# Causal mask of attention scores: from a TensorE matmul to a VectorE addition in the score bank

### What does this kernel compute?

```python
latent_kv = x @ w_kv_down
k, v = split(latent_kv @ w_kv_up)        # 16 heads of 64
q = x @ w_q
att = einsum('bqhd,bkhd->bhqk', q, k) * 64 ** -0.5
att = where(causal, att, -inf)
y = einsum('bhqk,bkhd->bqhd', softmax(att), v)
x = layernorm(x + y @ w_out)
x = layernorm(x + top-2 of 8 experts(x))
```

### What does the change do?

The mask matmul is gone from the score. VectorE adds a mask tile, transposed to match, to the diagonal tile or tiles in the score bank, and the exponential of such a unit waits for that addition (`masked`) in place of the score. A unit with two diagonal tiles gets one addition over both. The addition for unit n+1 stands at the start of VectorE's step n; where a step has a batch of four maxima, those for units n+2 and n+3 stand ahead of its third and fourth. The fp16 identity, still used late in the kernel, moves into memory that is reused.

```diff
+def on_diagonal(n):
+    c, parts = UNITS[n % NU]
+    return any(kb >= TPC * c for kb, _ in parts)
+def masked_up_to(n):
+    pairs, i = divmod(n + 1, UB)
+    return pairs * MASKED + sum(on_diagonal(m) for m in range(i))
+MASKED = sum(on_diagonal(n) for n in range(UB))
...
-                    if kb >= c * TPC:
-                        nc.tensor.matmul(part[:, 0:P], mask_qk[:, CH - P:CH], ident16[:, :], start=False, stop=False)
                     last = nc.tensor.matmul(part, ops[h][0:KB, KBS, keys], ops[h][0:KB, QB, qs], start=False, stop=True)
...
-            def exp(n, u):
+            def exp(n, u, m):
                 width = unit(n)[3]
                 wait(act, pv_done, u + (n - RING + 1))
-                act.wait_ge(scores, u + (n + 1))
+                if on_diagonal(n):
+                    act.wait_ge(masked, m + masked_up_to(n))
+                else:
+                    act.wait_ge(scores, u + (n + 1))
                 nc.scalar.activation(prob[:, n % RING, 0:width], score_bank[n % 2][:, 0:width], ACT.Exp).then_inc(exps, 1)
...
+            def mask_score(n, u, end):
+                if not (0 <= n < end and on_diagonal(n)):
+                    return
+                _, _, parts, _ = unit(n)
+                if len(parts) == 1:
+                    tile, mask = score_bank[n % 2][:, parts[0][2]:parts[0][2] + P], mask_kq[:, :]
+                else:
+                    tile = score_bank[n % 2][:, :].rearrange("p (v c) -> p v c", c=P)[:, 0:TPC:TPC - 1, :]
+                    mask = mask_kq[:, :].rearrange("p (o c) -> p o c", o=1).broadcast_to([P, 2, P])
+                dve.wait_ge(scores, u + (n + 1))
+                nc.vector.tensor_tensor(tile, tile, mask, ALU.add).then_inc(masked, 1)
...
+                ahead = first + 1
                 for i, row in enumerate(defer(rows)):
                     n = first + i
+                    if ahead <= n + 1:
+                        mask_score(n + 1, u, end)
+                        ahead = n + 2
...
+                        if w[0] == "max" and not is_first(w) and w[4] % BATCH >= 2:
+                            mask_score(n + w[4] % BATCH, u, end)
+                            ahead = n + w[4] % BATCH + 1
...
+            nc.gpsimd.affine_select(out=mask_kq[:, :], in_=fill[:, 0, :], pattern=[[1, P]], compare_op=ALU.is_ge,
+                                    fill=NEG, base=0, channel_multiplier=-1)
```

More of the change, by code:

```diff
@@ L287, in block_kernel @@
         ident = sb("ident", [P, P])
-        ident16 = sb("ident16", [P, P], F16)
+        mask_kq = sb("mask_kq", [P, P], BF16)
         wide_max = sb("wide_max", [P, NT + CH // 2])
@@ L323, in block_kernel @@
         logit, comb, comb_ws, rank = carve(NT, EXPERTS), carve(NT, EXPERTS), carve(NT, EXPERTS), carve(EXPERTS)
+        ident16 = carve(P // 2).bitcast(F16)
         comb16 = carve(NT * EXPERTS).bitcast(F16).rearrange("p (s t e) -> p s t e", s=2, e=EXPERTS)
@@ L359, in block_kernel @@
         exps = sem("exps")
+        masked = sem("masked")
         lo_dve, lo_pool = sem("lo_dve"), sem("lo_pool")
@@ L832, in do_work @@
                         .then_inc(w_loaded, DMA)
-            def exp(n, u):
+            def exp(n, u, m):
                 width = unit(n)[3]
                 wait(act, pv_done, u + (n - RING + 1))
-                act.wait_ge(scores, u + (n + 1))
+                if on_diagonal(n):
+                    act.wait_ge(masked, m + masked_up_to(n))
+                else:
+                    act.wait_ge(scores, u + (n + 1))
                 nc.scalar.activation(prob[:, n % RING, 0:width], score_bank[n % 2][:, 0:width], ACT.Exp).then_inc(exps, 1)
             def steps_of(p, rows, first, end):
-                u, k = base(act, p, UB), base(act, p, BODY_N)
+                u, k, m = base(act, p, UB), base(act, p, BODY_N), base(act, p, MASKED)
                 whole = [base(act, p, n) for n in BODY_BANK]
@@ L856, in steps_of @@
                     if n + 1 < end:
-                        exp(n + 1, u)
+                        exp(n + 1, u, m)
                     if end == UB and n == NU + 1:
@@ L1056, in steps_of @@
                         w = item.work
-                        ahead = w[0] in ("max", "row") and not is_first(w) and (w[1] == 0 or n >= UB)
-                        do_work(s, k, whole, item, p + 1 if ahead else p)
+                        if w[0] == "max" and not is_first(w) and w[4] % BATCH >= 2:
+                            mask_score(n + w[4] % BATCH, u, end)
+                            ahead = n + w[4] % BATCH + 1
+                        for_next = w[0] in ("max", "row") and not is_first(w) and (w[1] == 0 or n >= UB)
+                        do_work(s, k, whole, item, p + 1 if for_next else p)
                     if closes(n - LAG - 1, end):
@@ L1137, in per_tile @@
                 return ap.rearrange("p (t o) -> p t o", o=1).broadcast_to(wide)
+            nc.vector.tensor_copy(ident16[:, :], ident[:, :])
             rank_bc = rank[:, :].rearrange("p (o e) -> p o e", o=1).broadcast_to(wide)
@@ L1270, in _ @@
             pool.wait_ge(consts, 1)
[L1271 to L1274, removed]
+            nc.gpsimd.affine_select(out=ident[:, :], in_=fill[:, 1, :], pattern=[[-1, P]], compare_op=ALU.is_equal,
+                                    fill=0.0, base=0, channel_multiplier=1).then_inc(consts, 2)
+            nc.gpsimd.affine_select(out=mask_kq[:, :], in_=fill[:, 0, :], pattern=[[1, P]], compare_op=ALU.is_ge,
+                                    fill=NEG, base=0, channel_multiplier=-1)
             nc.gpsimd.memset(mask_qk[:, 0:CH - P], 0.0)
```

### What does the profiler show before the change?

The page is one execution under the profiler, slowest core; times in us unless marked ns, Lnnn a source line. Parts: engine busy times, 40 slices in busy tenths (PEclk is TensorE's granted clock), DMA queues, the critical chain, the costliest instruction groups (busy, mean ns, idle before and its releaser), DMA issues.

```text
span 802.8 us, 27816 instructions
## 1 busy us (share of the span) xinstructions
PE 773.0 (96%) x11373; PEld 507.9 (63%) x11373; DVE 601.2 (75%) x1556; ACT 469.3 (58%) x811; POOL 620.5 (77%) x632
## 2 busy tenths in 40 slices
PE   6899999999999999999999999999999999879996
PEld 2255666566656665666566656665666678757774
DVE  4878787878787878787868786878687723787887
ACT  4346666665666566666665666666666683235552
POOL 6678898889889898899799879988999994123443
PEclk9699999999999999999999999999999999999999
DMA  4620404040404040404040404130412400000000
GB/s 145 132 64 2 94 2 104 2 94 2 104 2 93 3 103 3 93 6 100 2 94 18 88 2 94 29 77 2 94 41 67 122 3 2 2 2 2 15 14 27
DMA packets 18796, 39.00 MB, mean 49 GB/s; under 512 B 2720, under 2 KB 10304, under 8 KB 18560
## 3 DMA queue, kind: packets, MB, share of 16 engines
q1 hardware_dynamic: 16624, 35.68, 20.0%
q10 hardware_dynamic: 2064, 1.70, 0.7%
HBM read 5.53 MB, written 1.05 MB: 8 GB/s over the span
## 4 chain that ended last, share of the span: by engine, by line
PE 73%; issue 11%; POOL 8%; DVE 2%; DMA 1%; POOLq 0%; ACT 0%; DVEq 0%; ACTq 0%
PE bank L591 14%; PE bank L588 14%; PE bank L607 10%; PE bank L542 10%; PE bank L608 8%; PE bank L618 8%; POOL prob_lo L1329 4%; POOL prob_lo L1309 4%; PE bank L490 2%; PE bank L491 2%; PE bank L492 2%; PE bank L590 2%; PE bank L553 2%; DVE part_max L1005 1%; DMA ops<-max_rows 1%
## 5 line engine op out<-in xcount | busy, mean ns | idle before, releaser
L1309 POOL TENSOR_TENSOR prob_lo<-prob 128x512 f16<-128x512 f32 (+1 forms) x576 | 556.5, 993 | 73.4 <-ACT prob L838 70.8
L838 ACT ACTIVATE prob<-bank 128x512 f32<-128x512 f32 (+1 forms) x576 | 329.0, 573 | 229.6 <-PE bank L591 218.0
L1005 DVE TENSOR_REDUCE part_max<-bank 128x1 f32<-128x512 f32 x384 | 238.2, 683 | 51.2 <-PE bank L542 49.5
L588 PE MATMUL bank<-ops 128*128 128x512 f16 (+3 forms) x640 | 222.1, 347 | 0.2 <-DMA ops<-max_rows 0.2
L591 PE MATMUL bank<-ops 96*128 96x512 f16 (+3 forms) x640 | 220.7, 350 | 0.0
L607 PEld LDWEIGHTS bank<-v_ext,prob 128*128 128x128 bf16 x2176 | 167.4, 99 | 80.1 <-issue 34.0
L607 PE MATMUL bank<-v_ext,prob 128*128 128x65 f16 x2176 | 212.6, 193 | 0.7 <-ACT prob L838 0.7
L608 PE MATMUL bank<-v_ext,prob 128*128 128x64 f16 x2176 | 211.4, 194 | 0.0
L608 PEld LDWEIGHTS bank<-v_ext,prob 128*128 128x128 bf16 x2176 | 156.4, 97 | 34.6
L618 PE MATMUL bank<-v_ext,prob_lo 128*128 128x65 f16 x2176 | 159.6, 193 | 0.9 <-POOL prob_lo L1309 0.8
L1002 DVE CUSTOM_DVE_ANT_0 bank<-bank,wide_max 128x128 f32<-128x128 f32 (+3 forms) x256 | 118.0, 523 | 14.9 <-PE bank L542 13.2
(11 more groups left out here) (165 smaller groups left out, 1170.1 us busy)
## 6 DMA issues: line engine op xcount, KB each, us to landing
ops<-pair_qk SPq DMA_DIRECT2D x62, 256.0 KB, 4.4
ops<-pair_qk SPq DMA_DIRECT2D x15, 512.0 KB, 4.6
w2T<-pair_qk SPq DMA_DIRECT2D x8, 256.0 KB, 5.6
w1T<-pair_qk SPq DMA_DIRECT2D x7, 256.0 KB, 5.9
w_cur<-w_all ACTq DMA_DIRECT2D x7, 192.0 KB, 4.7
x_sb<-in_L_attn_x_dram SPq DMA_DIRECT2D x4, 256.0 KB, 4.6
oT<-in_L_attn_w_kv_up_dram SPq DMA_DIRECT2D x1, 1024.0 KB, 8.3
ops<-pair_qk SPq DMA_DIRECT2D x8, 128.0 KB, 2.9
```

Of the source, the lines that this page charges most:

```text
L588: nc.tensor.matmul(part, ops[h][:, KA, keys], ops[h][:, QA, qs], start=True, stop=False)
L838: nc.scalar.activation(prob[:, n % RING, 0:width], score_bank[n % 2][:, 0:width], ACT.Exp).then_inc(exps, 1)
L1005: ins = nc.vector.tensor_reduce(part_max[:, t, g:g + 1], src[:, 0:n], AX.X, ALU.max)
L1309: nc.gpsimd.tensor_tensor(prob_lo[:, n % RING, 0:width], src, hi_of(src), ALU.subtract).then_inc(lo_pool, 1)
```

### How long did it take before?

| | before |
|---|---|
| time, median of 3 | 806.23 us |
| the profiled execution's own time | 804.53 us |
| its span | 802.8 us |
| granted TensorE clock, mean | 0.989 |
| PE matmul busy | 773.0 us (96%) |
| VectorE busy | 601.2 us (75%) |
| ScalarE busy | 469.3 us (58%) |
| GpSimd busy | 620.5 us (77%) |
| chain that ended last | PE 73%, issue 11%, GpSimd 8%, VectorE 2% |

### What did the forecast say?

TensorE was taken to bound the attention stage. Per head, a 1.5 us slip against 0.5 us of usable saving netted near +1 us, +15 us in all, discounted to +5 us: 811 us, range 798 to 822.

### Did it help?

Run time went up by 4.6%.

The kernel with the change takes 842.34 us (median of four runs, 841.82 to 844.84), against 806.14 us before: a ratio of 1.0457, with a 95% interval of 1.043 to 1.0483. It is 36 us slower.

The account below looks back on a forecast made before the run.

Parts of the forecast that it names:

- the sign: Whole kernel: slower with chance 0.60, faster 0.28, within 0.2% 0.12.
- TensorE bounds the stage, and the 256 mask matmuls are worth 14 us: Attention stage: TensorE is the limit; removing matmuls of 0.06 us each saves about 14 us, 0.9 us per head.
- The additions cost 0.25 us and 0.42 us, about 58 us in all: VectorE: 192 added operations, 0.25 us for 128 columns and 0.42 us for 256, estimated from a normalisation.
- 0.35 to 0.5 us: Between a score and its exponential: the delay added, which v work or maxima should hide in units 7 to 9, 18 to 20.
- In units 33 to 38: Six masked units, VectorE nearly full: score 37 about 1 us late, slip about 1.5 us by the score at 204.97.
- Units 7 to 9 and 18 to 20 have v work or maxima between their scores: Those units: a batch of maxima or v work between scores should hide the added 0.35 to 0.5 us.
- the rest of the head brings 0.5 us: Ahead of units 33 to 38: about 0.5 of the 0.9 us removed per head counts against the slip.
- The sum of +15 us: All heads: net near +1 us per head, +15 us in all, if every delay holds.
- discounted to +5: Whole kernel: +15 us cut to +5 us, because estimated lengths and PE's slack could absorb part.
- The other side: If VectorE waits little for score 33 and masks cost nearer 0.2 us: stalls 0.3 us per head, near 797 us.

### Why was the prediction wrong?

The forecast was 811 us, between 798 and 822, for a kernel of 806 us; the change took 842.34. It had the sign right (slower, with a chance of 0.60) and a loss of 5 us in place of 36.

A head is computed in 36 units, each one bank of scores; units 0 to 2, 7 to 9, 18 to 20 and 33 to 35 have a tile on the diagonal. Every third step VectorE also reduces a batch of four maxima for the next head and so frees four work banks that TensorE fills again; subtractions for projections and transposes free the same banks.

The main cause: VectorE carries out its instructions in order, and the mask additions, some of them placed between the maxima, wait for scores that TensorE writes later. VectorE stands still for 54.6 us in front of its 192 additions, the maxima and subtractions behind them release their work banks late, and TensorE, which has no slack there, stops for a bank. To show it, the masks were left out of the scores and 192 reductions of nearly the same length (323 ns against 340) put in the additions' places in VectorE's order, with no exponential waiting for them. With the reductions waiting for nothing the kernel took 804.89 us; with each waiting for its score, as the additions do, 841.47. The full change took 842.34. The ledger, in medians of kernels that were timed beside the kernel before at 805.3 to 806.1 us: the missing matmuls bring 9.4 us (with no mask at all, 796.41 against 805.78), VectorE's added work costs 8.5 us, the wait for the scores 36.6 us, and the exponentials' wait 0.9 us on top of these, no more than the noise. What the exponentials' wait would cost without VectorE's stops was not run and stays open.

Point by point:

- *TensorE bounds the stage, and the 256 mask matmuls are worth 14 us.* The mechanism held, the size was somewhat too large. With no mask at all the stage was 12 us shorter and the kernel 9.4 us faster. A missing matmul shortened its interval between scores by 0.05 to 0.06 us, except in the intervals behind unit 1 and, in odd heads, unit 34, which hold a batch of maxima and got no shorter. "Wait — 56ns, not 53.3ns?" in the page "TensorE: Matmul & The Clock Gate" of the Trainium skill gives 56 ns from one matmul of 128 columns to the next at the full clock; the 0.05 to 0.06 us of these traces, at a granted clock of 0.99 to 1.00 in the stage, agree.
- *The additions cost 0.25 us and 0.42 us, about 58 us in all.* Close: 65.2 us of records, with 0.43 us for 256 columns and 0.30 us for 128, and 0.34 and 0.20 us from the start of one to the start of the next instruction. The forecast also gave 0.35 to 0.5 us as what an addition puts between score and exponential; that figure has no row behind it.
- *In units 33 to 38, VectorE waits for score 33, its later work slides, score 37 comes late behind the exponential of unit 35, and by score 40 the slip is about 1.5 us per head.* VectorE's rows came almost as forecast: in one head the batch began at 206.38 us in place of 196.56, a shift of 9.82 us; so shifted, the forecast puts the end of the mask of unit 35 at 212.3 us, and it ended at 212.07. The size held too: over heads 2 to 14 the time from score 33 to score 40 grew by 1.42 us on average. The way from there to TensorE was mostly another one, so the agreement in size is partly luck. Counted from score 33, score 35 already came 0.68 us late on average, because a matmul for the maxima before it waited for a work bank, and in the kernel whose reductions wait for the scores but hold up no exponential the same stretch still grew by 1.14 us. Only the other 0.28 us needs the way through the exponentials.
- *Units 7 to 9 and 18 to 20 have v work or maxima between their scores, which hide the addition, so the rest of the head brings 0.5 us.* This step failed, and it is the main one. From score 4 to score 33 a head lost 1.07 us on average, which is 1.6 us on the wrong side and, times 15 heads, 24 us. The forecast asked only whether the exponential would be in time for the score bank. It did not ask what else stood in VectorE's order behind the mask. Ahead of unit 18 the mask stands before the fourth maximum of step 15, three steps ahead of its score; VectorE waits about 1.2 us there in even heads, and TensorE's next batch finds its fourth work bank taken (+1.10 us from score 19 to 20). It is the same stop of VectorE that the forecast had followed for unit 33, left out one trio earlier. Behind units 7 to 9 the v work did not hide the additions but was held up with them: the next batch of maxima waited for its subtraction (+0.50 us in even heads, +0.27 in odd ones, from score 10 to 11). With the masks ahead of a batch's fourth maximum moved behind it, the loss from score 4 to 33 fell to 0.40 us and the kernel took 822.46 us.
- *The sum of +15 us is discounted to +5, as TensorE's slack could absorb part of it.* This failed too. The sum of the rows had given +15 us, and no row showed slack to set against it. The discount cost 10 us and the rest of the head 24 us, together 3 us more than the distance from 811 to 842.
- *The other side: if VectorE waits little, 797 us.* With the mask behind the fourth maximum VectorE still waited 32.8 us and the kernel took 822.46 us, so 797 us was out of reach for this placement too. Even with no wait for scores, additions replaced by reductions that wait for nothing took 804.89 us.

"Engine vs sequencer instructions" in "PSUM — Partial Sum Buffer" of the Trainium skill says that VectorE's queue is strict FIFO. The rows agree: a maximum whose matmul had ended at 230.5 us started only at 233.12, behind the addition that waited 1.27 us.

### What carries over to other kernels?

Before an operation with a wait goes into the stream of an in-order engine, write down what stands behind it and who waits for that. Here the operations alone cost 8.5 us and their wait 36.6 us, because the engine freed buffers late that the bounding engine needed. Where the placement is free, put the wait behind work that is ready: moving three of the twelve masks of a head behind a maximum gave 20 us back. Use one test for every insertion, not only where the engine is fullest: when the producer's signal comes, and when the engine gets there. And when a row-by-row trace of a stretch gives a number, a discount needs a row of its own.

### What did the runs show of the hardware?

A VectorE addition of a mask (128 or 256 fp32 columns in place in PSUM, the mask in SBUF) took 340 ns on average here. An addition over as many columns with both inputs in SBUF, and its output in SBUF too, took 593 ns, and single ones up to 2.2 us, while GpSimd was reading SBUF for most of the time (632.5 us busy): 589 against 295 ns for 128 columns, 602 against 430 ns for 256. GpSimd's own subtraction went from 995 ns on average, in the kernel without masks, to 1013 ns. A VectorE reduction with one SBUF input, at the same places, took 323 ns, and GpSimd's subtraction was not slowed (993 ns before the change). "Who interferes with whom" in "SBUF — State Buffer" of the Trainium skill states that a VectorE instruction with two SBUF inputs contends with a GpSimd instruction that reads SBUF, and that one with at most one SBUF input, outside the two-port modes, does not. These runs agree, though the place of the output changed with the inputs and was not varied alone. There is a warning for experiments in it: the stand-in for an operation has to take its operands from the same memories, or it measures something else.
